# Rotary cross-attention and FFN on one core: the head's constants, weight permutation, layer norms, strip transfers and issue orders rebuilt

### Which function is being tuned?

```python
# x (4, 256, 256), ctx (4, 256, 128), pos (4, 256, 2), all float32; 32 heads of 8; D = 256, INTER = 1024
def rope(x, pos):                     # axial, 2 axes, 2 frequencies each
    ang = pos[..., :, None] * freqs   # freqs = 10000 ** (-arange(2) / 2)
    x1, x2 = pairs of each head
    return x1 * cos(ang) - x2 * sin(ang), x1 * sin(ang) + x2 * cos(ang)

def attention(x, ctx, pos):
    q = rope(x @ Wq, pos)
    k, v = split(ctx @ Wkv)
    k = rope(k, pos)
    w = softmax(q @ k.T / sqrt(8))    # per head, 256 x 256
    return (w @ v) @ Wout + bout

def ffn(h):
    scale = top_k(h @ gate_w, 2).sum(-1, keepdims=True)
    y = square(relu(h @ up_w)) @ down_w + (h @ expert_weight) * scale
    return layernorm(y) * ln_gamma + ln_beta

x = x + attention(layernorm(x), ctx, pos)
x = x + ffn(layernorm(x))
```

### Which lines change?

- The rows of the stacks that hold constants were written by full fills of both stacks on GpSimd. Now GpSimd fills a small tile of zeros and ones, and ScalarE's queue issues eight DMAs that spread it into those rows; the strips no longer wait for the constants, the score matmuls do.
- The permutation of the K and Q weights moves from ScalarE to GpSimd, and so does the spreading of the sines of batches 1 to 3.
- The norms of x of batches 1 to 3, and all of the second layer norm (`nm2`; of it only tile 7 was on VectorE), are applied on VectorE and no longer on GpSimd.
- The scatter of a high or low part is issued in single DMAs that stand in the orders by themselves; those of the first query tile are issued by ScalarE, the others by SP.
- The rotation buffers and their semaphores are split into one set for K and one for Q.
- The angle computation is cut in three items of VectorE's order, and all five orders are new; loads of `wout`, `up`, `down` and `expert` come behind the first strips. `S_PHASE` goes from 1 to 0.

```diff
--- before.py
+++ after.py
...
 PE_ORDER = """
-cT.0 V.0 TR.0 K.0 xT.0.0 cT.1 xT.0.1 Q.0.0 TR.1 TR.2 Q.0.1 xT.1.0 TR.3 K.1 V.1 cT.2 B.0.1 Q.1.0 B.0.2 xT.2.0
-B.0.3 K.2 MT.0 B.0.4 B.0.5 B.0.6 MT.1 B.1.7 Q.2.0 xT.3.0 B.2.8 MT.2 B.3.9 PV.0 B.4.10 MT.3 B.5.11 PV.1 MT.4
-B.6.12 B.7.13 PV.2 MT.5 B.8.14 B.9.15 PV.3 MT.6 B.10.16 o.0 B.11.17 PV.4 MT.7 B.12.18 aT.0 B.13.19 W.0 MT.8
-B.14.20 PV.5 B.15.21 PV.6 MT.9 B.16.22 x2T.0 B.17.23 up1.0 B.18.24 MT.10 PV.7 B.19.25 V.2 MT.11 B.20.26 cT.3
-PV.8 B.21.27 MT.12 K.3 B.22.28 PV.9 o.1 PV.10 B.23.29 Q.3.0 B.24.30 MT.13 aT.1 up0.0 B.25.31 MT.14 PV.11 B.26.32
-W.1 o.2 B.27.33 PV.12 MT.15 B.28.34 aT.2 E.0 W.2 B.29.35 PV.13 MT.16 B.30.36 x2T.1 dna.0 B.31.37 MT.17 dnb.0
...
+cT.0 TR.0 K.0 xT.0.0 Q.0.0 xT.0.1 Q.0.1 TR.1 TR.2 xT.1.0 TR.3 B.0.1 Q.1.0 B.0.2 V.0 cT.1 B.0.3 MT.0 K.1 B.0.4
+xT.2.0 V.1 B.0.5 cT.2 MT.1 B.1.6 Q.2.0 B.2.7 MT.2 K.2 B.3.8 PV.0 B.4.9 MT.3 xT.3.0 B.5.10 Q.3.0 B.6.11 MT.4 PV.1
+B.7.12 PV.2 B.8.13 MT.5 B.9.14 PV.3 B.10.15 o.0 MT.6 B.11.16 PV.4 aT.0 B.12.17 MT.7 W.0 B.13.18 PV.5 B.14.19
+MT.8 x2T.0 B.15.20 PV.6 up0.0 B.16.21 MT.9 up1.0 B.17.22 PV.7 V.2 B.18.23 MT.10 cT.3 B.19.24 K.3 PV.8 B.20.25
+MT.11 o.1 B.21.26 PV.9 aT.1 B.22.27 MT.12 B.23.28 PV.10 B.24.29 MT.13 W.1 B.25.30 PV.11 E.0 B.26.31 MT.14 o.2
+dna.0 B.27.32 x2T.1 dnb.0 B.28.33 MT.15 PV.12 aT.2 B.29.34 PV.13 W.2 B.30.35 MT.16 up1.1 B.31.36 PV.14 x2T.2
...
+ang.0 ang.1 ang.2 bn1.0.0 bn1.0.1 nm1.0.0 nm1.0.1 dK.k.0 pad.k.0 lo.k.0 dQ.q.0.0 pad.q.0.0 bn1.1.0 lo.q.0.0
+dQ.q.0.1 nm1.1.0 pad.q.0.1 lo.q.0.1 bn1.2.0 rd.0.0 rd.0.1 dQ.q.1.0 rd.0.2 rd.0.3 nm1.2.0 rd.1.0 rd.1.1 dK.k.1
+rd.1.2 rd.1.3 bn1.3.0 rd.2.0 rd.2.1 rd.2.2 rd.2.3 dQ.q.2.0 rd.3.0 rd.3.1 dK.k.2 rd.3.2 rd.3.3 nm1.3.0 rd.4.0
+rd.4.1 rd.4.2 rd.4.3 dQ.q.3.0 rd.5.0 rd.5.1 rd.5.2 rd.5.3 rd.6.0 rd.6.1 rd.6.2 rd.6.3 rd.7.0 rd.7.1 do.0 rd.7.2
...
-probe acT.0 wpermk sin aV.0 spr.0 wpermq aTR.0 spr.1 axT.0.0 acT.1 exptab hi.k.0 axT.0.1 aTR.1 hi.q.0.0 aTR.2
-axT.1.0 hi.q.0.1 aTR.3 aV.1 acT.2 hi.k.1 axT.2.0 hi.q.1.0 aMT.0 aMT.1 hi.k.2 ex.0.0 ex.0.1 axT.3.0 ex.0.2 ex.0.3
-aMT.2 ex.1.0 ex.1.1 hi.q.2.0 aPV.0 ex.1.2 aMT.3 ex.1.3 ex.2.0 ex.2.1 aPV.1 aMT.4 ex.2.2 ex.2.3 ex.3.0 ex.3.1
...
+ldpos probe cst.0 acT.0 sin spr.0 aTR.0 axT.0.0 hi.k.0 axT.0.1 hi.q.0.0 shi.q.0.0.0 shi.q.0.0.1 shi.q.0.0.2
+shi.q.0.0.3 slo.q.0.0.0 slo.q.0.0.1 aTR.1 hi.q.0.1 aTR.2 axT.1.0 aTR.3 exptab cst.1 acT.1 aV.0 aMT.0 axT.2.0
+hi.k.1 acT.2 aV.1 aMT.1 hi.q.1.0 ex.0.0 ex.0.1 ex.0.2 aMT.2 ex.0.3 ex.1.0 ex.1.1 aPV.0 hi.k.2 ex.1.2 aMT.3
+axT.3.0 ex.1.3 hi.q.2.0 ex.2.0 ex.2.1 ex.2.2 aMT.4 ex.2.3 aPV.1 ex.3.0 ex.3.1 aPV.2 ex.3.2 ex.3.3 aMT.5 ex.4.0
...
-ident stackq.0 stackk.0 vconst.0 vconst.1 rs1.0.0 rs1.0.1 stackq.1 rs1.1.0 stackk.1 nm1.1.0 rs1.2.0 nm1.2.0
-pad.k.1 rs1.3.0 lo.k.1 xb.0 pad.q.1.0 mh.0 nm1.3.0 lo.q.1.0 xb.1 mh.1 pad.k.2 xb.2 mh.2 lo.k.2 xb.3 pad.q.2.0
-mh.3 lo.q.2.0 mh.4 mh.5 mh.6 mh.7 mh.8 mh.9 rs2.0 nm2.0 x2b.0 mh.10 sq1.0 mh.11 mh.12 pad.k.3 mh.13 lo.k.3
...
+ident fill wpermk wpermq rs1.0.0 rs1.0.1 spr.1 vconst.0 vconst.1 rs1.1.0 rs1.2.0 mh.0 xb.0 xb.1 pad.k.1 mh.1
+pad.q.1.0 lo.k.1 lo.q.1.0 mh.2 rs1.3.0 xb.2 pad.k.2 mh.3 pad.q.2.0 lo.k.2 mh.4 lo.q.2.0 xb.3 mh.5 mh.6 mh.7
+rs2.0 mh.8 x2b.0 mh.9 sq0.0 sq1.0 mh.10 mh.11 pad.k.3 pad.q.3.0 mh.12 lo.k.3 lo.q.3.0 mh.13 mh.14 rs2.1 x2b.1
...
-ldc.0 ldwkv ldx.0.0 ldx.0.1 ldwq ldc.1 ldx.1.0 ldwout ldexpert ldup lddown ldc.2 ldx.2.0 ldc.3 ldx.3.0 ldvec
-shi.k.0 slo.k.0 slo.q.0.0 shi.q.0.0 shi.q.0.1 slo.q.0.1 shi.k.1 slo.k.1 shi.q.1.0 sM.0 slo.q.1.0 sM.1 sM.2 sM.3
-sM.4 sM.5 sM.6 sM.7 sM.8 sM.9 shi.k.2 shi.q.2.0 sM.10 slo.k.2 slo.q.2.0 sM.11 sM.12 sM.13 sM.14 sM.15 sM.16
...
+ldwkv ldc.0 ldwq ldx.0.0 ldx.0.1 ldx.1.0 ldc.1 ldc.2 ldx.2.0 ldx.3.0 ldc.3 shi.k.0.0 shi.k.0.1 slo.k.0.0
+slo.k.0.1 shi.k.0.2 shi.k.0.3 ldvec shi.q.0.1.0 slo.q.0.1.0 slo.q.0.1.1 shi.q.0.1.1 shi.q.0.1.2 shi.q.0.1.3
+ldwout ldup lddown ldexpert sM.0 shi.k.1.0 shi.k.1.1 shi.k.1.2 sM.1 slo.k.1.0 slo.k.1.1 slo.q.1.0.0 slo.q.1.0.1
+sM.2 shi.k.1.3 shi.q.1.0.0 shi.q.1.0.1 shi.q.1.0.2 shi.q.1.0.3 sM.3 sM.4 sM.5 sM.6 sM.7 sM.8 sM.9 shi.k.2.0
+shi.k.2.1 shi.k.2.2 slo.k.2.0 slo.k.2.1 shi.k.2.3 sM.10 shi.q.2.0.0 shi.q.2.0.1 shi.q.2.0.2 shi.q.2.0.3
...
-S_PHASE = 1
+S_PHASE = 0
...
     tokens_of = lambda b: [(0, P), (P, N)] if b == 0 else [(0, N)]
-    ROPE = {}
-    for b in range(B):
-        ROPE[("k", b)] = len(ROPE)
-        for p in range(len(tokens_of(b))):
-            ROPE[("q", b, p)] = len(ROPE)
+    ROPE = {("k", b): b for b in range(B)}
+    ROPE.update({("q", b, p): p if b == 0 else b + 1 for b in range(B) for p in range(len(tokens_of(b)))})
 
     def job(e):
 
-        return ROPE[e[1:]]
+        return ROPE[e[1:4] if e[1] == "q" else e[1:3]]
...
+        fill = sb("fill", [HG * 4, 2, N])
...
-        by_cos, by_sin, rotated = (sb(n, [P, 2, N]) for n in ("by_cos", "by_sin", "rotated"))
+        by_cos, by_sin, rotated = ({w: sb(f"{n}_{w}", [P, 2, N]) for w in "kq"} for n in ("by_cos", "by_sin", "rotated"))
...
         def turn_pairs(eng, e):
 
-            n = cols(e)
-            ins = eng.tensor_tensor(rotated[:, 0, n], by_cos[:, 0, n], by_sin[:, 1, n], ALU.subtract)
-            ins = eng.tensor_tensor(rotated[:, 1, n], by_cos[:, 1, n], by_sin[:, 0, n], ALU.add)
-            ins.then_inc(rotated_ready, 1)
+            n, w = cols(e), e[1]
+            eng.tensor_tensor(rotated[w][:, 0, n], by_cos[w][:, 0, n], by_sin[w][:, 1, n], ALU.subtract)
+            eng.tensor_tensor(rotated[w][:, 1, n], by_cos[w][:, 1, n], by_sin[w][:, 0, n], ALU.add)\
+                .then_inc(rotated_ready[w], 1)
 
         def low_part(eng, e):
-            n = cols(e)
-            eng.tensor_tensor(lo[e[1]][:, :, n], rotated[:, :, n], hi[e[1]][:, :, n].bitcast(f32), ALU.subtract)\
-                .then_inc(lo_ready, 1)
+            n, w = cols(e), e[1]
+            eng.tensor_tensor(lo[w][:, :, n], rotated[w][:, :, n], hi[w][:, :, n].bitcast(f32), ALU.subtract)\
+                .then_inc(lo_ready[w], 1)
+
+        def spread_out(eng, e):
+
+            tiles = slice(0, T) if e[1] == 0 else slice(T, U)
+            eng.wait_ge(trig_ready, 1)
+            of = trig[:, tiles, :, :].rearrange("p t s a -> p (t s) a").unsqueeze(3)
+            of = of.broadcast_to((P, 2 * (tiles.stop - tiles.start), 4, G))
+            for i in range(HG):
+                to = spread[:, tiles, :, strip(i)].rearrange("p t s (a g) -> p (t s) a g", a=4)
+                ins = eng.activation(to, of, ACT.Copy) if e[1] == 0 else eng.tensor_copy(to, of)
+            ins.then_inc(spread_ready[e[1]], 1)
+
+        def to_strips(eng, e):
+
+            what, w, b, n = e[0], e[1], e[2], cols(e)
+            to = (kstack if w == "k" else qstack)[b % 2]
+            source, ready = (hi[w], hi_ready[w]) if what == "shi" else (lo[w], lo_ready[w])
+            copies = {("shi", "k"): (0, 1), ("slo", "k"): (2,), ("shi", "q"): (0, 2), ("slo", "q"): (1,)}[what, w]
+            done = k_sent[b] if w == "k" else q_sent[b, e[3]]
+            eng.wait_ge(ready, job(e) + 1)
+            if b >= 2:
+                eng.wait_ge(st_free, HG * T * NM * (b - 1))
+            c, half = copies[e[-1] // 2], e[-1] % 2
+            eng.dma_start(to[2 * c + half::8, :, n].bitcast(f32), source[:, half, n].bitcast(f32)).then_inc(done, 16)
 
...
-                    w, b, n = e[1], e[2], cols(e)
-                    to = (kstack if w == "k" else qstack)[b % 2]
-                    source, ready = (hi[w], hi_ready) if what == "shi" else (lo[w], lo_ready)
-                    copies = {("shi", "k"): (0, 1), ("slo", "k"): (2,), ("shi", "q"): (0, 2), ("slo", "q"): (1,)}[what, w]
-                    done = k_sent[b] if w == "k" else q_sent[b, e[3]]
-                    sp.wait_ge(ready, job(e) + 1)
-                    if b < 2:
-                        sp.wait_ge(stack_const, 2 * b + 2)
-                    else:
-                        sp.wait_ge(st_free, HG * T * NM * (b - 1))
-                    for c in copies:
-                        for half in range(2):
-                            rows = to[2 * c + half::8, :, n]
-                            sp.dma_start(rows.bitcast(f32), source[:, half, n].bitcast(f32)).then_inc(done, 16)
+                    to_strips(sp, e)
                 elif what == "sM":
                     M = e[1]
                     b, t, m = place(M)
                     taken(sp, ("MT", M))
+                    sp.wait_ge(stack_const[b % 2], 64)
                     for part in range(2):
...
-                elif what == "stackq":
-                    pool.memset(qstack[e[1]][:].bitcast(f32), 0.0).then_inc(stack_const, 1)
-                elif what == "stackk":
-                    pool.memset(kstack[e[1]][:].bitcast(f32), 1.0).then_inc(stack_const, 1)
+                elif what == "fill":
+                    pool.memset(fill[:, 0, :], 0.0).then_inc(fill_ready, 1)
+                    pool.memset(fill[:, 1, :], 1.0).then_inc(fill_ready, 1)
...
+                elif what == "spr":
+                    spread_out(pool, e)
```

(137 more changed lines are left out.)

80 lines of the change are left out of this document (31 added, 49 removed).

### Where does the old version spend its time?

The page is one execution under the profiler, slowest core; times in us unless marked ns, Lnnn a source line. Parts: engine busy times, 40 slices in busy tenths (PEclk is TensorE's granted clock), DMA queues, the critical chain, the costliest instruction groups (busy, mean ns, idle before and its releaser), DMA issues.

```text
span 230.7 us, 6725 instructions
## 1 busy us (share of the span) xinstructions
PE 201.5 (87%) x2448; PEld 161.8 (70%) x2448; DVE 139.6 (61%) x284; ACT 122.0 (53%) x281; POOL 97.1 (42%) x180
## 2 busy tenths in 40 slices
...
## 3 DMA queue, kind: packets, MB, share of 16 engines
...
## 4 chain that ended last, share of the span: by engine, by line
PE 69%; DVE 8%; DMA 4%; SPq 4%; issue 4%; POOL 4%; ACT 4%; POOLq 0%; DVEq 0%; ACTq 0%
PE ps_bg L742 25%; PE ps_st L768 11%; PE ps_bg L892 11%; PE ps_bg L844 10%; PE ps_bg L736 7%; PE ps_s L757 6%; SPq L364 4%; DMA qstack<-mT 2%; ACT probs L552 2%; POOL x2n L311 2%; DVE ang L606 1%; DMA pos_sb<-in_fside_BxSx 1%; DVE mneg L666 1%; DMA qstack<-hi_q 1%; DVE by_sin L650 1%
## 5 line engine op out<-in xcount | busy, mean ns | idle before, releaser
L666 DVE TENSOR_REDUCE mneg<-ps_s 128x2 f32<-128x512 f32 x128 | 82.3, 684 | 27.9 <-PE ps_s L757 27.0
L552 ACT ACTIVATE probs<-ps_st 128x512 f32<-128x512 f32 x128 | 71.2, 593 | 23.8 <-PE ps_st L768 23.5
L768 PE MATMUL ps_st<-qstack,kstack 32*128 32x128 f32 x512 | 46.8, 288 | 4.8 <-DMA qstack<-mT 2.5
L768 PEld LDWEIGHTS ps_st<-qstack,kstack 32*128 32x128 f32 x512 | 36.1, 188 | 18.1 <-issue 11.5
L757 PE MATMUL ps_s<-kstack,qstack 30*128 30x256 f32 x256 | 36.7, 347 | 3.4 <-DMA qstack<-hi_q 1.9
L844 PE MATMUL ps_bg<-probs,vaug 128*32 128x128 f32 x1024 | 34.2, 275 | 0.1
L742 PE MATMUL ps_bg<-x2nT,up 128*128 128x128 f32 x256 | 31.8, 279 | 1.2 <-ACT moe L578 1.0
L742 PEld LDWEIGHTS ps_bg<-x2nT,up 128*128 128x128 f32 x256 | 29.8, 192 | 2.8 <-ACT moe L578 1.2
L892 PE MATMUL ps_bg<-down,inner 128*128 128x256 f32 x128 | 28.9, 380 | 0.0
L844 PEld LDWEIGHTS ps_bg<-probs,vaug 128*32 128x32 f32 x1024 | 26.3, 110 | 3.2 <-issue 0.7
L308 POOL TENSOR_TENSOR inner<-whole 128x512 f32<-128x512 f32 x14 | 14.5, 1039 | 31.0 <-ACT whole L585 22.6
...
## 6 DMA issues: line engine op xcount, KB each, us to landing
...
qstack<-mT SPq DMA_DIRECT2D x64, 4.0 KB
...
```

Of the source, the lines that this page charges most:

```text
L552: act.activation(probs[M % NPROBS][:, i, :, :, :], ps_st[k % NST][:].rearrange("p (s t n) -> p s t n", s=2, t=T), ACT.Exp, scale=SCALE).th ...
L666: dve.tensor_reduce(mneg[M % NNEG][:, i, :], ps_s[k % NS][:].rearrange("p (s k) -> p s k", s=2), AX.X, ALU.max, negate=True).then_inc(s_fr ...
L768: return pe.matmul(ps_st[ST_NO[M, i] % NST][:, at:at + P], kstack[b % 2][strip(i), 2 * m + s, tile(k)], qstack[b % 2][strip(i), 2 * m + s, ...
```

### How long did it take before?

| | before |
|---|---|
| time, median of 2 runs | 235.2 us (231.94 to 238.46) |
| profiled execution, its own time | 232.47 us |
| its profiled span | 230.7 us |
| TensorE matmul busy | 201.5 us (87%) |
| VectorE busy | 139.6 us (61%) |
| ScalarE busy | 122.0 us (53%) |
| GpSimd busy | 97.1 us (42%) |
| mean granted TensorE clock | 0.957 of full |

### What did the forecast say?

The prediction took TensorE to bound the kernel behind 50 us, with gain possible where it is not busy. From 232.5 us of the profiled execution it took 6 us for the head and 2 us for the body: 224.5 us, range 216 to 232.

### Did it help?

The edit cost 3.1% of the run time.

| | before | after |
|---|---|---|
| median | 234.65 us (231.06 to 238.46, 10 runs) | 240.02 us (237.23 to 249.35, 11 runs) |
| ratio after/before | | 1.0307, 95% interval 1.024 to 1.0375 |
| profiled execution, its own time | 232.47 us | 237.23 us |
| profiled span | 230.7 us | 235.3 us |
| mean granted TensorE clock | 0.957 | 0.953 |

The change made the kernel 3.1% slower. The forecast was 224.5 us, 4.3% faster. The ratio leaves out executions that fell in a slower state, so it is not the ratio of the two medians.

The account below looks back on a forecast made before the run.

Parts of the forecast that it names:

- 6 us won by an earlier first score matmul: Head: the first score matmul, at 28.14 us before, starts near 22 us, and this counts as 6 us won.
- 2 us in the body: Behind 50 us: x2n leaves GpSimd, where it takes 1.25 us twice on the chain, for VectorE; 2 us counted.
- The head's compute is faster: Head: with the stack fills gone from GpSimd, the spread transposes come about 3 us earlier.
- First score near 22 us: Head: start expected for the first score matmul, from the earlier transposes and faster strip issue, less 1 us charged for ScalarE's issues.
- the two issue queues: Head: issuing strip transfers from two queues, with separate rotation buffers, should save about 4 us more.
- The tail, forecast as nothing: End of the kernel: it holds the same matmuls, so no gain was counted.
- The clock, counted as nothing: TensorE at half clock from about 31 to 47 us: nothing counted, though a denser start may give up to 6 us.
- The slower way that the forecast named: Body: new orders make engines wait on each other, clock low another 20 us; about 241 us; chance of slower 0.07.

### Why was the prediction wrong?

The forecast was 224.5 us, from 6 us won by an earlier first score matmul and 2 us in the body (behind 50 us). The measured change was 3.1% slower. Three steps of the forecast's 6 us failed: it left out how long the strips take to land beside other transfers, it had no term for the moved loads, and it counted an earlier first score as time won. Point by point:

- **The head's compute is faster: right.** The spread transposes started at 8.4 us, not 10.85 us, and the angle copy took 0.29 us, not 3.35 us. That is 2.4 us of the 3 us that the forecast gave it.
- **First score near 22 us: wrong, it came at 26.8 us** (before: 28.1 us). This is the step that failed first. The forecast priced the two issue queues by what issuing costs, 0.6 us each, and left out what the DMA engines had to carry. In the changed kernel the last strip of low parts took 6.97 us on the chain to land, behind three loads of vectors (`bout`, `gamma`, `beta`) that had been put between the key and the query strips. With only these moved ahead of the key strips the first score started at 23.2 us. The page "DMA: Bandwidth & Descriptors" of the Trainium skill, section "Issuing engines are not separate DMA queues", says that transfers from all issuing engines run on the same 16 DMA engines, and that a second issuer saves only the issue time; the trace agrees, as the strip that took 6.97 us was issued by ScalarE and the vectors by SyncE.
- **The sum had no term for the loads: this decided the sign.** Besides the vectors, the change moved 2.5 MB of weights from ahead of the strips to just ahead of the first transposed maximum. That 4 KB transfer then took 5.66 us, against 1.6 us in the body of the kernel before, and the first transposed score came at 41.8 us, later than the 40.6 us of the kernel before, in spite of everything won ahead of it. Up to 50 us TensorE was idle for 20.5 us, against 14.6 us.
- **An earlier first score was counted as time won: wrong by itself.** With the vectors ahead of the strips and the weights in 14 small transfers the first score did come at 22.4 us, as forecast, and the kernel took 233.7 us, 1.001 of before. TensorE was idle for 14.8 us up to 50 us, against 14.6 us, with the clock low for about as long (18 and 17 us). The new order puts projections and transposes that stood ahead of the first scores (`V.0`, `cT.1`, `K.1`, `V.1`, `cT.2`) behind them, so the scores start earlier with less done ahead of them. That this reordering is why nothing was won is argued from the order; no run isolates it.
- **The body was to gain 2 us: in direction right, by an unproven cause.** TensorE's idle time from 50 to 200 us fell from 8.8 to 4.4 us. The forecast put its gain down to the norm that left GpSimd, which stood three times on the chain of the kernel before and not twice; no run moved the norm alone. The tail, forecast as nothing, lost 1.2 us.
- **The clock, counted as nothing: right.** It was at half for about 17 us of the first 50 us before and after the change: in one stretch from 30 to 47 us before, in three (from about 15, 22 and 42 us) after it. Over the whole span it was at half for 19.8 us before and 22.1 us after.
- **The slower way that the forecast named (engines waiting on each other in the body, by the new orders) is not what made the 3.1%.** The body had less idle time, and a kernel with all the new orders of the computing engines ran level with the kernel before once its loads were placed otherwise.

**The main cause is where the bulk transfers stand against small transfers that TensorE waits for, here the vectors ahead of the query strips and the 2.5 MB block of weights ahead of a transposed maximum.** Four measurements carry it. With the vectors ahead of the key strips and the weights one block behind the fourth transposed maximum the changed kernel was at 1.036 of before, with a 5.9 us stall behind the block. With the block cut in 14 transfers that start at the same place and stand between the later maxima, it took 233.7 us, 1.001 of before (0.995 to 1.007), against 1.031 for the change as it was; its profiled span was 5.4 us shorter than with the block whole. The new load order put into the kernel before, with nothing else changed, made that 4.7% slower. And all loads back at their old place left the changed kernel at 1.032, with the first score waiting 7.0 us for a strip of keys; with the 1 MB of constants filled by GpSimd again and not sent by DMA it was at 1.011. So the old load order does not by itself undo the loss.

In the kernel before, the weights were issued from 4.2 to 8.7 us and the first strips at 18.4 us, and TensorE waited for no transfer in between. The change added 1 MB of DMA work and issues the first strips at 14.1 us. With the change as it was, TensorE waited 4.1 us for the strip behind the vectors, while the 5.7 us of the first transposed maximum were mostly covered by its other work. With the loads moved, the block stood ahead of a long wait wherever it was tried: 8.8 us for the first transposed maximum (vectors moved), 5.1 and 5.9 us for the transposed scores behind the fourth maximum, 7.0 us for the first score with all loads ahead of the strips. The DMA engines were 70 to 89% busy in the first 28 us of these kernels. A nearly full start is not needed for the harm, though: in the kernel before with the new load order they were 44% busy in the first 28 us and 86% from 28 to 50 us, and TensorE waited 7.3 us for the first transposed maximum.

**What stays open.** With the block dissolved, the first transposed score came 5.5 us earlier than before the change, and the time was no shorter. The trace shows TensorE idle for 25.4 us, against 29.2 us before, and busy for 208.4 us, against 201.5 us; in it the clock was at 1.2 GHz (half) for 31.8 us, against 19.8 us, and the 12 us more lie behind 50 us. By an estimate from these rows they account for most of the longer busy time (12 us at half clock do 6 us of work, and TensorE was busy for 6.9 us more). But this profiled execution took 235.7 us, against a median of 233.7 us, and others with a mean clock of 0.965 to 0.973 ended no earlier than the kernel before did at such clocks. So the clock alone does not explain it, and a cost of the new orders that the gain in the head paid for is not ruled out. No run isolates the clock or the orders. None gives the constants' cost in the load order of the change, or puts the block in another issue queue: whether the small transfers stood behind it in their queue or beside it in the DMA engines is open.
